# Attention over an adjacency matrix: turning the first group's keys with TensorE instead of the DMA queue

### What is the reference?

```python
h = jnp.maximum(_layernorm(x), 0.0)          # x: 4096 x 512, float32
q = h @ Wq.T + bq                            # all weights 512 x 512
k = key @ Wk.T + bk                          # key, value: 4096 x 512
v = value @ Wv.T + bv
scores = jnp.einsum('nd,md->nm', q, k) / 64  # 4096 x 4096
s = scores * adj                             # adj: 4096 x 4096 of 0 and 1
s = jnp.where(jnp.abs(s) < 1e-05, -1e9, s)
prob = softmax(s)
out = x + jnp.einsum('nm,md->nd', prob, v) @ Wm.T + bm
```

### What does the change do?

A key job is now transposed as it was loaded, in fp32, by eight TensorE transposes into banks 0 and 1. ScalarE copies the two banks back over the loaded tiles, GpSimd sums these, and ScalarE and VectorE write the split halves directly into `k7`. The DMA transposes of the first group are gone, and a buffer is free for the next load once its halves are split. The split of a job comes one value step later than before. The sum of key squares of the second group goes to bank 3. `row_scales` is cut in two: the statistics of the second rows stand in step 18, their scales in step 20; the ReLU of these rows and what follows it move two or three steps back.

```diff
         def kjob_at(i):
-            return [((i - 5) // 2, (i - 5) % 2)] if 5 <= i < 21 else []
+            return [((i - 6) // 2, (i - 6) % 2)] if 6 <= i < 22 else []
+        def kturn_at(i):
+            return [(i - 5) // 2] if 5 <= i < 21 and i % 2 == 1 else []
...
             def next_kjob(j):
-                sp.wait_ge(s_kT[j % 3], 16 * (j // 3))
+                sp.wait_ge(s_klo[j % 3], 2 * (j // 3))
                 load_kjob(kjob_tile(j), j % 3)
...
-            for j in range(8):
-                transpose_kjob(j)
-                if j and j + 2 < 8:
-                    next_kjob(j + 2)
-                if j == 0:
-                    store_q(0)
-                    store_v(1)
-                if j == 2:
-                    store_v(2)
-                if j in (3, 5):
-                    u = (j - 3) // 2
+            store_q(0)
+            for j in range(3, 8):
+                next_kjob(j)
+                if j < 6:
+                    store_v(j - 2)
+                else:
+                    u = j - 6
                     sp.wait_ge(s_ksq, 7 + u)
                     load_adj(0, u)
-                if j == 4:
-                    store_v(3)
-                if j == 6:
-                    transpose_h(1)
-                    load_x(2)
+            transpose_h(1)
+            load_x(2)
...
+            def turn_keys(j):                                   # TensorE
+                buf, n = j % 3, j // 3
+                pe.wait_ge(s_kin[buf], 32 * (n + 1))
+                if j == 0:
+                    pe.wait_ge(s_kscale, 1)
+                else:
+                    pe.wait_ge(s_kcp, 2 * j)
+                for c in range(2):
+                    for d in range(DT):
+                        last = nc.tensor.transpose(bank[c][:, d * P:(d + 1) * P], kj_in_blocks[buf][c][:, d, :], ident)
+                    last.then_inc(s_kps, 1)
...
             for i in range(V_EARLY):
                 v_transpose(i + 2)
+                for j in kturn_at(i):
+                    turn_keys(j)
                 v_product(i)
...
+            def keys_out(j):                                    # ScalarE
+                for c in range(2):
+                    act.wait_ge(s_kps, 2 * j + c + 1)
+                    nc.scalar.activation(kj_in[j % 3][c], bank[c][:, :], ACT.Copy).then_inc(s_kcp, 1)
+            def key_hi(j, part):
...
+                nc.scalar.activation(k7_slots[j // 4][:, j % 4, first:first + size, 0, :],
+                                     kj_f[buf][:, first + 4:first + 4 + size, :],
+                                     ACT.Copy, scale=sc_k[0][:, 3:4]).then_inc(s_khi[buf], 1)
...
                 v_rows_hi(i + 2)
+                for j in kturn_at(i):
+                    keys_out(j)
                 v_hi(i)
...
-                if i == 19:
+                if i == 21:
                     nc.scalar.activation(warm[:, 0:1], ones[:, 0:1], ACT.Exp)
                     relu(1)
...
+                for j, part in kjob_at(i):                      # VectorE
+                    key_lo(j, part)
-                if i == 16:
+                if i == 18:
+                    row_stats(1)
+                if i == 20:
                     row_scales(1)
-                if i == 19:
+                if i == 22:
                     h_lo(1)
-                if i == 20:
+                if i == 23:
                     h_dots(1)
-                for j, part in kjob_at(i):
-                    kjob_lo(j % 3, j // 3, part, 0)
```

More of the change, by code:

```diff
@@ L75, in adjacency_attention @@
               for u in range(2)]
-        k7_blocks = [kib(28 * u, 28).bitcast(fp16).rearrange("p (k b n) -> p k b n", k=4, n=P) for u in range(2)]
+        k7_slots = [kib(28 * u, 28).bitcast(fp16).rearrange("p (k o h m) -> p k o h m", k=4, o=7, h=2) for u in range(2)]
         k7_rows = [kib(28 * u, 28).bitcast(fp16).rearrange("p (k m) -> p k m", k=4) for u in range(2)]
@@ L118, in adjacency_attention @@
         kj_in = [[kib(at + 5, 2), kib(at + 3, 2)] for at in KJ]
+        kj_in_blocks = [[kib(at + 5, 2, "p (d n) -> p d n", d=DT), kib(at + 3, 2, "p (d n) -> p d n", d=DT)] for at in KJ]
         kj_h = [kib(at, 7).bitcast(fp16).rearrange("p (o h n) -> p o h n", o=7, h=2) for at in KJ]
@@ L223, in adjacency_attention @@
         s_klo = [sem(f"s_klo{i}") for i in range(3)]
-        s_kT = [sem(f"s_kT{i}") for i in range(3)]
+        s_kps = sem("s_kps")
+        s_kcp = sem("s_kcp")
         s_kTa = sem("s_kTa")
@@ L292, in adjacency_attention @@
         KEY_TOP = (2, 9)
+        KEY_SUM_BANK = (0, 3)
         def v_bank_T(i):
@@ L338, in kjob_tile @@
                 return 8 * (j // 4) + j % 4
[L340 to L343, removed]
-                if j == 0:
-                    sp.wait_ge(s_rows_ps, 3)
-                    sp.nop(nofuse=True)
-                if j == 6:
-                    sp.wait_ge(s_kT[2], 32)
-                    sp.nop(nofuse=True)
-                sp.dma_start_transpose(k7_blocks[j // 4][:, j % 4], kj_rows[buf]).then_inc(s_kT[buf], 16)
             def next_kjob(j):
-                sp.wait_ge(s_kT[j % 3], 16 * (j // 3))
+                sp.wait_ge(s_klo[j % 3], 2 * (j // 3))
                 load_kjob(kjob_tile(j), j % 3)
@@ L492, in _ @@
                     else:
-                        sp.wait_ge(s_kT[0], 48)
+                        sp.wait_ge(s_klo[0], 6)
                     load_kjob(GT + kjob_tile(job), 0)
@@ L541, in kjob @@
                 s = kj_f[buf]
-                gp.wait_ge(s_kin[buf], 32 * (n + 1))
                 nc.gpsimd.tensor_tensor(s[:, 7, :], s[:, 3, :], s[:, 5, :], ALU.subtract).then_inc(s_ktj[buf], 1)
@@ L550, in _ @@
             for j in range(8):
+                gp.wait_ge(s_kcp, 2 * j + 2)
                 kjob(j % 3, j // 3)
             for j in range(8):
+                gp.wait_ge(s_kin[0], 32 * (3 + j + 1))
                 kjob(0, 3 + j)
@@ L623, in v_transpose @@
                     pe.wait_ge(s_q32, DT)
+                    pe.wait_ge(s_kscale, 2)
                 for d in range(DT):
@@ L670, in _ @@
                         else:
-                            pe.wait_ge(s_kscale, 1)
+                            pe.wait_ge(s_q32, DT)
                         pe.wait_ge(s_ksq, 4 * g + 4)
-                        nc.tensor.matmul(bank[0][:, 0:4], ones, key_sq[:, 4 * g:4 * g + 4], start=True, stop=True
+                        nc.tensor.matmul(bank[KEY_SUM_BANK[g]][:, 0:4], ones, key_sq[:, 4 * g:4 * g + 4], start=True, stop=True
                                          ).then_inc(s_kall, 1)
@@ L689, in scores @@
                         for buf in range(3):
-                            pe.wait_ge(s_kT[buf], 16 * ((2, 1, 1), (3, 3, 2))[u][buf])
-                        pe.wait_ge(s_kscale, 2)
+                            pe.wait_ge(s_klo[buf], 2 * ((2, 1, 1), (3, 3, 2))[u][buf])
+                        pe.wait_ge(s_kcp, 16)
                     if b == NR:
@@ L809, in key_squares @@
                                      ).then_inc(s_ksq, 1)
+            def keys_out(j):
[3 more added lines that the diff above has]
+            def key_hi(j, part):
+                buf, n = j % 3, j // 3
+                first, size = ((0, 4), (4, 3))[part]
+                act.wait_ge(s_ktj[buf], 2 * n + 1 + part)
+                if part == 0:
+                    if j == 0:
+                        act.wait_ge(s_kscale, 1)
+                        act.wait_ge(s_rows_ps, 3)
+                    if j == 6:
+                        act.wait_ge(s_klo[2], 4)
+                else:
+                    act.wait_ge(s_kt[buf], 2 * n + 2)
+                nc.scalar.activation(k7_slots[j // 4][:, j % 4, first:first + size, 0, :],
+                                     kj_f[buf][:, first + 4:first + 4 + size, :],
+                                     ACT.Copy, scale=sc_k[0][:, 3:4]).then_inc(s_khi[buf], 1)
             def kjob_hi(buf, n, part, g):
@@ L852, in q_hi @@
                     if pair == 1:
-                        act.wait_ge(s_kT[1], 48)
+                        act.wait_ge(s_klo[1], 6)
                 else:
@@ L881, in _ @@
                         nc.scalar.activation(sc_k[g][:, 0:1], bound_sq[:, 1 + g:2 + g], ACT.Sqrt).then_inc(s_root, 1)
-                if i == 19:
+                if i == 21:
                     nc.scalar.activation(warm[:, 0:1], ones[:, 0:1], ACT.Exp)
                     relu(1)
-                if i == 5:
-                    act.wait_ge(s_kscale, 1)
                 for j, part in kjob_at(i):
-                    kjob_hi(j % 3, j // 3, part, 0)
+                    key_hi(j, part)
             def first_sum(b, u):
@@ L1065, in kjob_lo, with key_lo, row_stats @@
                                                ALU.mult, ALU.subtract).then_inc(s_klo[buf], 1)
-            def row_scales(pair):
+            def key_lo(j, part):
+                buf, n = j % 3, j // 3
+                first, size = ((0, 4), (4, 3))[part]
+                dve.wait_ge(s_khi[buf], 2 * n + part + 1)
```

(10 more changed lines are left out.)

### What did one profiled run look like?

One profiled execution on the slowest core, in us unless ns is written; L12 is line 12 of the kernel. 1 busy time (PEld: TensorE's weight loads), 2 busy tenths in 40 slices (PEclk: granted clock), 3 DMA queues, 4 the chain that ended last, 5 costly groups with the idle time before them and its releaser, 6 DMA issues.

```text
span 1534.8 us, 19211 instructions
## 1 busy us (share of the span) xinstructions
PE 1491.5 (97%) x7190; PEld 719.0 (47%) x7190; DVE 1138.0 (74%) x1915; ACT 689.6 (45%) x853; POOL 116.7 (8%) x103
## 2 busy tenths in 40 slices
PE   8987889999999999999999999999999999999998
PEld 3543444555554545555544344444444444444443
DVE  5756598878878887887877567777777777777774
ACT  3655455545545554455554333333333333333332
POOL 0203100000010000100001000000001111111000
PEclk9998999999999999999999999999999999999999
DMA  9779438696776769777784998676666666676654
GB/s 354 224 203 234 106 90 206 161 223 163 166 186 161 194 151 215 185 167 173 180 190 128 313 250 247 175 175 175 168 177 171 171 174 171 173 175 175 175 124 110
DMA packets 425472, 282.31 MB, mean 184 GB/s; under 512 B 363681, under 2 KB 363681, under 8 KB 425122
## 3 DMA queue, kind: packets, MB, share of 16 engines
q1 hardware_dynamic: 425378, 281.07, 70.6%
HBM read 147.86 MB, written 42.99 MB: 124 GB/s over the span
## 4 chain that ended last, share of the span: by engine, by line
PE 85%; DVE 5%; DMA 3%; SPq 2%; issue 2%; ACT 2%; POOL 1%; DVEq 0%; ACTq 0%
PE bank L737 40%; PE bank L679 35%; PE bank L647 5%; DMA arena<-arena 1%; SPq L350 1%; PE bank L573 1%; PE bank L640 1%; PE bank L586 1%; DMA arena<-k_scr 1%; DVE arena L1062 1%; DMA arena<-in_L_gnn_key_dram 1%; SPq L427 1%; DVE arena L1247 1%; DMA arena<-in_L_gnn_Wv_dram 0%; ACT arena L819 0%
## 5 line engine op out<-in xcount | busy, mean ns | idle before, releaser
L737 PE MATMUL bank<-arena 128*128 128x512 f16 x3072 | 705.5, 380 | 3.1 <-DMA arena<-arena 3.1
L679 PE MATMUL bank<-arena 128*128 128x512 f16 x2688 | 625.1, 380 | 3.8 <-DMA arena<-k_scr 3.0
L737 PEld LDWEIGHTS bank<-arena 128*128 128x128 f16 x3072 | 301.1, 98 | 367.8 <-DMA arena<-arena 3.9
L679 PEld LDWEIGHTS bank<-arena 128*128 128x128 f16 x2688 | 263.1, 98 | 317.5 <-DVE arena L1232 5.2
L910 ACT ACTIVATE arena<-arena 128x1024 f32<-128x1024 f32 x128 | 134.9, 1054 | 409.9 <-DVE arena L1247 409.9
L918 ACT ACTIVATE arena<-arena,neg_max 128x2048 f32<-128x2048 f32 x64 | 128.0, 1999 | 132.4 <-DVE neg_max L1266 132.4
L1247 DVE SCALAR_TENSOR_TENSOR arena<-arena,c_all 128x1024 f32<-128x1024 f32 x128 | 166.3, 1300 | 19.6 <-DVE arena L1232 3.6
L1259 DVE CUSTOM_DVE_ANT_0 arena<-arena 128x1024 f32<-128x1024 f32 x128 | 158.3, 1237 | 18.4
L1274 DVE SCALAR_TENSOR_TENSOR arena<-arena 128x1024 f16<-128x1024 f32 x128 | 155.7, 1217 | 3.9 <-ACT arena L932 3.9
L1220 DVE SCALAR_TENSOR_TENSOR arena<-bank,inv_qk,arena 128x512 f32<-128x512 f32 x64 | 48.0, 751 | 139.4 <-PE bank L679 139.4
L932 ACT ACTIVATE arena<-arena 128x1024 f16<-128x1024 f32 x128 | 134.1, 1048 | 4.6 <-DMA arena<-arena 3.5
(11 more groups left out here) (158 smaller groups left out, 890.3 us busy)
## 6 DMA issues: line engine op xcount, KB each, us to landing
arena<-in_adj_dram SPq DMA_DIRECT2D x64, 1024.0 KB, 6.2
q_scr<-arena SPq DMA_DIRECT2D x16, 896.0 KB, 6.0
arena<-q_scr SPq DMA_DIRECT2D x16, 896.0 KB, 5.5
arena<-in_L_gnn_value_dram SPq DMA_DIRECT2D x8, 1024.0 KB, 14.4
arena<-in_x_dram SPq DMA_DIRECT2D x16, 512.0 KB, 4.7
arena<-in_L_gnn_key_dram SPq DMA_DIRECT2D x8, 1024.0 KB, 6.9
arena<-in_L_gnn_key_dram SPq DMA_DIRECT2D x32, 256.0 KB, 3.4
o_scr<-arena SPq DMA_DIRECT2D x32, 256.0 KB, 3.0
```

The costliest lines, as they stand in the source:

```text
L679: ins = nc.tensor.matmul(bank[target][:, :], q7[b % 2][:, hq, qo, f * P:(f + 1) * P], k7[u][:, :, ko, hk, f, :], start=(first and i == 0), ...
L737: last = nc.tensor.matmul(bank[O_BANK + r][:, :], pT[j % 2][:, hp, q % 2 * 4 + k, :], v16[:, t, hv, :], start=(t == 0 and i == 0), stop=(t ...
```

### How fast was the old version?

| what | value |
|---|---|
| median of three runs | 1536.54 us (1535.27 to 1539.23) |
| profiled execution | 1536.58 us, span 1534.8 us |
| TensorE matmuls (PE) | 1491.5 us busy, 97% of the span |
| VectorE (DVE) | 1138.0 us, 74% |
| ScalarE (ACT) | 689.6 us, 45% |
| GpSimd (POOL) | 116.7 us, 8% |
| PE busy, 100 to 120 / 120 to 140 / 140 to 160 us | 12.86 / 17.87 / 12.75 us |
| granted TensorE clock in the same three stretches | 0.93 / 0.84 / 0.84 |
| PE busy, 240 to 300 us | 60.00 us, clock 1.00 |

### What was expected?

TensorE, full from about 240 us, was the bound, so its arrival at the first score product counted: 99.4 + 2 + 42.4 + 6 + 2.5 + 3 = 155.3 us, 13 us earlier than 168.4. Forecast 1523.5 us, range 1516 to 1531.

### What happened to the run time?

Run time stayed within half a per cent, down by 0.44%.

The changed kernel took 1528.31 us (median of five runs, 1527.47 to 1529.58) against 1535.27 us for the kernel before on the same chips (median of five runs, 1533.68 to 1539.23). The ratio is 0.9956, 95% interval 0.994 to 0.9973: faster by 0.3 to 0.6%, about 7 us. The profiled execution has a span of 1526.8 us.

The account below looks back on a forecast made before the run.

Parts of the forecast that it names:

- That the key loads waited for their buffers: SyncE queue: DMA transposes of 8.15, 4.28 and 4.25 us, each followed by a tile load that had to wait for its buffer.
- What there was to win: 14 value steps after the key sum: 42.4 us needed at 3.03 us each, 69 us taken, some 26 us to win.
- The cost of turning: TensorE, five key tiles after step 9: two groups of four transposes per tile, at most 0.60 us each, 6 us.
- The two ScalarE copies of a job: Copies from PSUM, near 0.68 us each: 2 us on the path in steps 5 to 9, later none.
- The scale chain: Second rows, 6 us from statistics to key split: its first part moves into slack, charged 2.5 us.
- The late tile: Sixth and seventh tiles, loaded behind a store of values and a load of adjacency: TensorE waits in order, 3 us.
- VectorE has slack, so the shift should carry through: First block: VectorE has slack until 185 us, so the 13 us earlier first score product should carry through.
- TensorE's time from 240 us on as fixed: From about 240 us on TensorE is full and its time does not change.

### Why was the prediction right, and which steps missed?

**The main cause.** TensorE no longer waits for keys that the SyncE queue turns. In the kernel before, each transpose of a key job (a pair of key tiles) held that queue for 4.2 to 9.0 us, the load of a later job stood behind it, and VectorE and TensorE stood behind the load. Between 60 and 170 us TensorE waited 18.3 us for VectorE's split of the value rows; now it waits 1.7 us for that and 5.1 us for key tiles. The 14 value steps between the key sum at the end of step 9 and the first score product took 69.0 us, and 56.4 us now. With the turning on TensorE, and the scale chain of the second rows put back where it was, the kernel took 1530.35 us and kept its gain (ratio 0.9962, the whole change 0.9956). With the moved scale chain alone it took 1534.52 us against 1535.71 us, which can't be told from no change.

**That the key loads waited for their buffers: this step missed.** The prediction named the right loads and the wrong reason. The SyncE queue in the kernel before (start us, us):

```profile
95.52 4.20 SPq L350 DMA_TRANSPOSE arena<-arena  x1
...
101.73 8.15 SPq L350 DMA_TRANSPOSE arena<-arena  x1
109.92 1.05 SPq L335 DMA_DIRECT2D arena<-in_L_gnn_key_dram  x2
```

The load at 109.92 us needs the buffer that the transpose of 95.52 us sets free, and no transpose landed later than 11.1 us after its start, so the buffer was free by 106.6 us. The load went out 0.04 us after the queue was done with the next transpose. The other two loads that the prediction named, at 126.45 and 148.18 us, had their buffers for at least 4.2 and 8.1 us. So they waited for the queue. What was not tried is the kernel before with each load put ahead of the transpose in the queue; a part of the gain might be had that way. Nor do the runs separate the held queue from the full transfer engines: that the queue was the cost rests on the chain of waits.

**What there was to win.** The prediction took the value steps for waiting, not for working: 14 undisturbed steps need 42.4 us and took 69, so 26 us were there. This held in the main. With the DMA transposes gone and nothing in their place, the steps took 46.5 us, 22.5 less, and the kernel 1514.27 us, 21.4 us less than before, the moved scale chain included.

**The cost of turning.** The forecast was 6 us on TensorE for the five late jobs; the trace has 0.87 us for each at full clock, 4.35 us. The two ScalarE copies of a job were put at 0.68 us each and took 0.616. They were to cost 2 us on the path in steps 5 to 9; the trace shows 0.8 for them and the first three turns together (that key sum lies at 101.42 us instead of 99.43, and 1.16 us of the difference were there before the first turn). The scale chain was charged with 2.5 us; the trace shows one wait of TensorE behind it, 0.59 us. All these terms were too high. The Trainium skill, "TensorE: Matmul & The Clock Gate", Part 4, says that a transpose by TensorE lands in PSUM and has to be copied from there, and gives about 275 ns for one of 128 x 128 bf16 in a kernel. The trace agrees with a mean record of 293 ns for the fp32 blocks, but the records overlap: eight of them end within 0.87 us.

**The late tile, the term that was mis-sized.** The prediction gave 3 us to TensorE's wait for key jobs whose loads stand in the SyncE queue behind a store of values and a load of adjacency. The seventh job alone cost more. Its load stood behind the fourth store of values, which waited for its data until 126.06 us. TensorE waited 4.69 us for it, then lost 1.1 us on its turn (1.97 instead of 0.87) and 0.65 us on the next product (3.25 instead of 2.60): 6.4 us. The granted clock was 1.00 from 127 to 132 us, in most of which TensorE stood idle, then 0.58 up to 134.7 us and 0.82 up to 138 us. The sixth job, loaded behind a store as well, added a wait of 0.45 us; the eighth, the only one behind a load of adjacency, was not waited for. With the loads of the last two jobs ahead of the store and of the adjacency, the wait for the seventh was gone, the steps took 49.9 us instead of 56.4, and the kernel took 1522.05 us, 6.3 us less. So about 3.4 us of these 6.4 were not in the forecast, the largest of its misses. The transposes wait in TensorE's own order, so a tile that is late stops the values too.

**"VectorE has slack, so the shift should carry through": this step missed.** The first score product was forecast at 155.3 us and came at 157.84, of which 1.16 us were there before the first turn: the first key sum, ahead of all turns, lies at 69.98 instead of 68.82 us in the two traces. That it came so near is in part luck, as the terms that were too high made up for much of the late tile. And of the 10.6 us gained at that point only 8.8 reached the first weighing (the first product of probabilities and values) and 8.0 the end. From the first score product to the first weighing the changed kernel takes 64.75 us instead of 62.92. Of these 1.83 us two waits of TensorE make 1.56: 1.19 us for a value split that VectorE does behind the late split of the second rows, and 0.37 us at the first weighing for the probabilities, which a DMA transpose turns. With the scale chain put back the first of these waits was gone, the second was 0.80 us, and the stretch took 63.83 us, but the score products began 159.73 us into the span instead of 157.84. So in these traces the move of the chain costs there about half of what it gives ahead.

**A third piece is given back at the middle.** The prediction took TensorE's time from 240 us on as fixed. But where the second group of keys replaces the first, TensorE waits for it to come from DRAM. The waits of TensorE from 800 to 900 us, in the kernel before:

```profile
PE bank L679 <- DMA arena<-k_scr: 3.0, 1, 3.0
```

and in the changed kernel:

```profile
PE bank L684 <- DMA arena<-k_scr: 4.7, 1, 4.7
```

The wait was 4.6 us in the kernels with the scale chain put back and with the loads ahead, 3.7 us without any turning, and 2.7 us with the scale chain alone. Why this load comes later against TensorE was not tried and stays open. The product behind this wait starts at 868.58 instead of 875.89 us, 7.3 us earlier, and the end is 8.0 us earlier; where the 0.7 us come from is open.

**Together.** The direction and its cause held, and the measured time lies inside the range. The centre was 4.8 us too low: the wait for the seventh job was counted at half its price, and the loss behind the value steps at nothing, while the turns, their copies and the scale chain were priced too high.

### What carries over to other kernels?

When work moves from a transfer queue to an engine that takes its instructions in order, every operand of it becomes a point where all of that engine's work can stop: look at what stands ahead of each load in the queue, and put the loads that the bounding engine waits for ahead of stores that nobody waits for. Price such a wait with the slower instructions behind it; here they made 4.69 us into 6.4. To learn what a step costs at all, leave it out once: the kernel without any turning gave the size of the whole prize, 21.4 us, of which the change took 7 and the change with two key loads moved ahead in the queue 13.7.

### What did the runs show of the hardware that was not expected?

A DMA transpose of one key job (128 x 3584 fp16, 0.92 MB) holds the issuing queue itself. From the trace of the kernel before, the transposes of L350 with the least, median and most ns in the queue, and, of the same instructions, the time from issue until the data landed (us):

```profile
L350 SPq DMA_TRANSPOSE arena<-arena x8: 4198/5038/8992, 95.5 to 162.8; - x8
...
DMA to landing us min/median/max: 6.1/7.6/11.1
```

The queue does nothing else in those 4.2 to 9.0 us, while two plain loads of 256 KB behind such a transpose took it 0.83 to 1.07 us together. Why a transpose holds the queue longer at one time than at another was not tried. The Trainium skill, "DMA: Bandwidth & Descriptors", section "Latency and other measured facts", gives 261 GB/s for a DMA transpose with a non-contiguous middle dimension and about 350 to 400 GB/s for a contiguous one; the estimates from these are 3.5 us and 2.3 to 2.6 us for 0.92 MB. The trace differs from both: none landed in less than 6.1 us, and the median was 7.6 us, beside other transfers.

The eight fp32 transposes of 128 x 128 by which TensorE turns one key job as loaded took 0.87 us, 0.11 us each. Behind the wait of 4.69 us they took 1.97 us.
